# Expert network in pairs of 128-slot tiles, the up weights as stationary operand, loops per expert

## The chip, the cores and the metric

The kernel runs on one core of a Trainium2 chip. The metric is the device time of one execution in microseconds, the median of several runs. A profiled execution has its own time and a span, from its first to its last instruction.

## What is computed

A cross-attention layer and then a mixture of experts, over 4 x 512 tokens of width 256; only the second part is touched. Cut to it:

```python
x = x + xattn(layernorm(x), ctx_1024, ...)          # 16 heads, 64 context rows per batch
xf = layernorm(x).reshape(-1, 256)
probs = softmax(xf @ router_w + router_b)           # 8 experts
top_w, top_idx = top_k(probs, 2)
comb = sum(top_w[..., None] * one_hot(top_idx, 8), axis=1)
for e in range(8):
    h = gelu(xf @ expert_up[e].T)                   # 256 -> 1024, exact gelu
    output += comb[:, e:e+1] * (h @ expert_down[e].T)
x = x + output
```

## The kernel before

Everything is float32. Where a product must keep float32's accuracy, each operand is split into a high part (float32r) and a low part, and three matmuls are added up in PSUM: high x high, high x low, low x high (helper `three`, lines 1110 to 1114).

The engines run programs of their own, joined by semaphores that are written out by hand; the order of the work is the order of the code. The attention works batch by batch. At its end the router has written a 264-column row per token (256 normalised values and 8 gates) to the DRAM tensor `rows`, the attention's result is in `out`, and `slot` holds, for each expert, the token numbers in 16 columns of 128 slots; columns that are not filled point to 128 spare rows of zeros. VectorE then works out a table with one word per tile (lines 981 to 1032): which column a tile takes, which of two weight buffers, whether the next expert's weights are to be split in it. An expert has at least two tiles.

One tile of 128 slots goes like this:

- POOL (`gather`, `add`, lines 431 to 455): reads the tile's column from the table, copies that column of `slot` into an index tile, and gathers 128 rows into one of two places of `xr` (ring of two); later copies the column again and adds the tile's result `y` to `out` with an accumulating indirect transfer. A one-element addition (`settle`, L415) stands ahead of each transfer. In the loop the order is gather of tile t+2, add of t-1, gather of t+3, add of t.
- TensorE (`tile`, lines 1407 to 1421): transposes x (2 matmuls, L1361, after the gather), down product of the tile before (L1391, L1392), eight transposes of the activation h (L1369), and the up product of the next tile (`three`, L1112 to L1114, into bankC). In the up product the activation is stationary and the up weights move, 512 columns a matmul, so h comes out with slots on partitions and must be transposed for the down product. In the down product the transposed h is stationary, and high and low down weights move side by side, 512 columns, then the low part of h with 256.
- ScalarE: gelu out of PSUM (L636), high parts of x (L627) and of the transposed h (L632), the scaled second half of the result (L641), and the high parts of the next expert's weights (L649, L653).
- VectorE: low parts of x (L1041), of the transposed h (L1047) and of the weights (L1065, L1070), the gate column (L1039), and the result (L1054).
- SP: loads the raw weights of expert e (2 MB, L327 and L329) when VectorE has split those of expert e-1; the weights of experts 0 and 1 are loaded and split during the attention. Two buffers hold split weights, one holds raw ones (`raw`, which is `xall`).

The weights of the next expert are split in the second tile of an expert. On TensorE, the wait for the next tile's gather stands ahead of the down product of the tile before.

## Time and profile before

| | |
|---|---|
| median of 3 runs | 500.32 us (497.16 to 500.60) |
| the profiled execution's own time | 500.65 us |
| its span | 498.7 us |
| TensorE busy / weight loads | 408.6 us (82%) / 326.2 us (65%) |
| VectorE, ScalarE, POOL busy | 250.0, 193.7, 197.4 us |
| mean granted TensorE clock | 0.888 of full speed |

Matmuls are pipelined: a matmul's own duration holds its latency, so the distance from one start to the next is the price of one in a run of them. Times in a timeline count from the start of the span. "idle before" names what ended an engine's wait.

### The profile page before, as it was taken

The numbers are of one execution on the slowest core, as the hardware profiler recorded it, in microseconds if no ns is written. First come the engines' busy times: TensorE is split into PE (matmuls) and PEld (weight loads), VectorE is DVE, ScalarE is ACT, GpSimd is POOL, SyncE is SP. The second block draws the span as 40 slices with busy tenths as digits, with TensorE's granted clock in tenths as the row PEclk, the third lists the DMA queues.
The fourth block names the chain that finished last, engine by engine and source line by source line (L and its number), as shares of the span: only waits on it lengthen the run. The fifth ranks groups of instructions, "written<-read, shape, count | busy, mean of one in ns | idle before, by whom it ended". The sixth has DMA issues, their size and how long they took to land.

```text
span 498.7 us, 9385 instructions
## 1 busy us (share of the span) xinstructions
PE 408.6 (82%) x2138; PEld 326.2 (65%) x2139; DVE 250.0 (50%) x678; ACT 193.7 (39%) x355; POOL 197.4 (40%) x281
## 2 busy tenths in 40 slices
PE   3896879769786864389999797979888899999980
PEld 2664667556564452278888685868777788888870
DVE  3385667895888535623336135352626237323330
ACT  2353445332332222034447254443536347443430
POOL 2525455150515001224555256262535255555541
PEclk9798999897897756589999799897989799999996
DMA  8602013010300101612223425252434222222221
GB/s 295 228 2 84 1 43 123 7 42 0 127 14 30 44 0 43 223 33 28 40 43 66 167 43 187 46 180 41 152 80 147 80 37 43 43 43 35 40 39 14
DMA packets 21199, 36.54 MB, mean 73 GB/s; under 512 B 2560, under 2 KB 15360, under 8 KB 21184
## 3 DMA queue, kind: packets, MB, share of 16 engines
q1 hardware_dynamic: 14176, 26.50, 15.0%
q0 software_dynamic: 7008, 9.86, 11.8%
q8 instruction: 7, 0.11, 0.1%
q14 instruction: 8, 0.07, 0.0%
HBM read 27.11 MB, written 9.24 MB: 73 GB/s over the span
## 4 chain that ended last, share of the span: by engine, by line
PE 58%; DVE 12%; issue 10%; DMA 9%; POOL 4%; ACT 4%; POOLq 1%; ACTq 1%; DVEq 0%; SPq 0%
PE bankC L1391 11%; PE bankC L1112 7%; PE bankC L1114 7%; PE bankC L1113 7%; DMA xr<-rows,idx_g 7%; PE bankC L1392 5%; PE bankB L1369 4%; PE bankA L1361 2%; PE bankA L1201 2%; PE bankM L1288 2%; POOL idx_g L437 1%; PE bankB L1112 1%; PE bankB L1202 1%; DVE put L890 1%; POOL rstd L343 1%
## 5 line engine op out<-in xcount | busy, mean ns | idle before, releaser
L1391 PE MATMUL bankC<-dn_w,q_h 128*128 x288 | 114.0, 430 | 1.2 <-DVE q_l L1047 1.2
L1392 PE MATMUL bankC<-dn_w,q_l 128*128 x288 | 84.7, 294 | 0.0
L1391 PEld LDWEIGHTS bankC<-dn_w,q_h 128*128 128x128 f32 x288 | 58.9, 205 | 13.9 <-issue 1.4
L454 POOL DMA_INDIRECT out<-x2T,idx_s x36 | 58.0, 1611 | 21.5 <-issue 21.5
L1112 PE MATMUL bankC<-up_w,xnT_h 128*128 (+1 forms) x144 | 60.9, 423 | 0.9 <-DVE xnT_l L1041 0.9
L1392 PEld LDWEIGHTS bankC<-dn_w,q_l 128*128 128x128 f32 x288 | 58.9, 205 | 0.0
L1054 DVE SCALAR_TENSOR_TENSOR x2T<-bankC,gate,x2T 128x256 f32<-128x256 f32 x36 | 17.4, 483 | 82.0 <-ACT x2T L641 72.2
L1114 PE MATMUL bankC<-up_w,xnT_l 128*128 (+1 forms) x144 | 57.6, 400 | 0.0
L1113 PE MATMUL bankC<-up_w,xnT_h 128*128 (+1 forms) x144 | 57.3, 398 | 0.0
L636 ACT ACTIVATE raw<-bankC 128x512 f32<-128x512 f32 x72 | 43.1, 599 | 24.7 <-PE bankC L1114 24.7
L443 POOL DMA_INDIRECT xr<-rows,idx_g x38 | 42.5, 1117 | 23.5 <-issue 23.5
L415 POOL TENSOR_TENSOR prime<-prime 1x1 f32<-1x1 f32 x74 | 13.6, 183 | 92.2 <-DVE x2T L1054 80.0
L1047 DVE TENSOR_TENSOR q_l<-bankB,q_h 128x512 fp32r<-128x512 f32 x72 | 46.1, 680 | 0.8 <-ACT q_h L632 0.7
L641 ACT ACTIVATE x2T<-bankC,gate 128x256 f32<-128x256 f32 x36 | 17.0, 471 | 69.7 <-PE bankC L1392 69.7
L627 ACT ACTIVATE xnT_h<-bankA 128x256 fp32r<-128x256 f32 x37 | 14.3, 386 | 64.6 <-PE bankA L1361 64.6
L632 ACT ACTIVATE q_h<-bankB 128x512 fp32r<-128x512 f32 x72 | 38.9, 595 | 0.3 <-PE bankB L1369 0.3
L1369 PE MATMUL bankB<-cst,raw 128*128 128x128 f32 x288 | 37.6, 273 | 0.5 <-ACT raw L636 0.5
L1369 PEld LDWEIGHTS bankB<-cst,raw 128*128 128x128 f32 x288 | 33.0, 141 | 2.3 <-ACT raw L636 0.8
L437 POOL COPY idx_g<-slot 128x1 int32 (+1 forms) x38 | 28.6, 752 | 14.8 <-DVE slot L978 14.5
L343 POOL TENSOR_TENSOR rstd<-var,cst 128x2 f32<-128x2 f32 (+2 forms) x10 | 9.2, 916 | 58.0 <-DVE var L794 50.7
L1041 DVE TENSOR_TENSOR xnT_l<-bankA,xnT_h 128x256 fp32r<-128x256 f32 x37 | 15.6, 423 | 32.4 <-ACT xnT_h L627 32.4
L1114 PEld LDWEIGHTS bankC<-up_w,xnT_l 128*128 128x128 f32 x144 | 27.5, 191 | 6.7
(210 smaller groups left out, 771.6 us busy)
## 6 DMA issues: line engine op xcount, KB each, us to landing
xall<-up SPq DMA_DIRECT2D x6, 1024.0 KB, 5.3
xall<-down SPq DMA_DIRECT2D x6, 1024.0 KB, 7.8
rows<-xr SPq DMA_DIRECT2D x4, 528.0 KB, 3.4
raw<-up SPq DMA_DIRECT2D x4, 512.0 KB, 4.6
raw<-down SPq DMA_DIRECT2D x4, 512.0 KB, 6.1
out<-xall SPq DMA_DIRECT2D x4, 512.0 KB, 2.8
xall<-x SPq DMA_DIRECT2D x1, 1536.0 KB, 8.3
cst<-const SPq DMA_DIRECT2D x1, 640.0 KB, 8.3
```

Source lines behind the costliest of these rows:

```text
L437: g.tensor_copy(idx_g[:, ring:ring + 1], slot[:, bass.ds(col, 1)]).then_inc(g_gi, 1)
L443: g.indirect_dma_start(xr[:, ring, :], None, rows, bass.IndirectOffsetOnAxis(idx_g[:, ring:ring + 1], 0), bounds_check=T + P - 1).then_inc ...
L454: g.indirect_dma_start(out, bass.IndirectOffsetOnAxis(idx_s[:, 0:1], 0), y, None, bounds_check=T + P - 1, compute_op=ALU.add).then_inc(d_a ...
L632: a.activation(hT_h[:, n * 512:(n + 1) * 512], bankB[n][:, :], ACT.Identity).then_inc(a_fhT, 1)
L636: a.activation(hbuf[:, n * 512:(n + 1) * 512], bankC[:, n, :], ACT.Gelu).then_inc(a_gelu, 1)
L1047: v.tensor_tensor(hT_l[:, o], bankB[n][:, :], hT_h[:, o].bitcast(F32), ALU.subtract)\
L1112: mm(out_, left_h, right_h, start=first, stop=False)
L1113: mm(out_, left_h, right_l, start=False, stop=False)
L1114: return mm(out_, left_l, right_h, start=False, stop=last)
L1369: last = nc.tensor.transpose(bankB[n][:, m * P:(m + 1) * P], hbuf[:, o:o + P], ident)
L1391: mm(bankC[:, 2, :], hT_h[:, o], wd, start=(m == 0), stop=False)
L1392: last = mm(bankC[:, 2, 0:D], hT_l[:, o], wd[:, 0:D], start=False, stop=(m == KF - 1))
```

## The change

The expert network is written anew; the attention stays but for the places of some buffers.

- The unit of work is a pair of tiles of one expert (256 slots), or a single tile where an expert's number of tiles is odd. The table of tiles is gone: VectorE writes the number of tiles per expert and the number of units before each expert, and every engine runs a loop over experts (`every_expert`: expert 0, three passes of two experts, expert 7). In it the first unit is always a pair; a loop over seven possible later units (`UNITS` is 8) holds an If for a pair and for a single.
- In the up product the weights are stationary (128 hidden units at a time, 8 groups) and x moves: 256 columns in a pair, 128 in a single. h comes out with hidden units on partitions, and its transposes go. In the down product h is stationary, and the high down weights, the low ones and, with the low part of h, the high ones again move, 256 columns each, into one bank per tile of the pair (`bankB`).
- ScalarE writes gelu from three banks of PSUM into `hbuf`; VectorE splits it from SBUF (`h_split`: a copy, then a subtraction). ScalarE alone writes the result, scaled by the gate; it then waits for the adds of the unit before.
- POOL copies two columns of `slot` at once, and issues gather, add, gather, add for the two halves: in the call for unit n the adds are those of unit n-2. The index copy for adds moves to VectorE (`address`). Every unit gathers and adds two halves, also a single, whose second half points to spare rows. One call more and two adds follow the last unit. The second add of a unit waits for the first.
- The next expert's weights are split in the first pair of an expert, in eight pieces of 512 columns instead of four of 1024.
- The three transfers that fill spare rows with zeros move from SP's queue to POOL's, ahead of POOL's first reciprocal root. The activation table for gelu is loaded when VectorE has cleared `y`.

```diff
+        def every_expert(eng, expert):
+            expert(0, 0, None)
+            with eng.Fori(0, NE // 2 - 1) as i:
+                expert(2 * i + 1, 1, 0)
+                expert(2 * i + 2, 0, 1)
+            expert(NE - 1, 1, None)
+
+        def later_units(eng, tiles, pair, single):
+            with eng.Fori(1, UNITS) as u:
+                with eng.If(tiles > 2 * u):
+                    with eng.If(tiles > 2 * u + 1):
+                        pair(u)
+                    with eng.Else():
+                        single(u)
...
@@ sync
-                    sp.wait_ge(v_wlo, 8 + 4 * (e - 2))
+                    sp.wait_ge(v_wlo, 16 + 8 * (e - 2))
@@ gpsimd
+            def address(n, col):
+                if not (isinstance(n, int) and n == 0):
+                    pool.wait_ge(d_gather, 32 * n)
+                    settle(2)
+                g.tensor_copy(idx_g[:, :], slot[:, bass.ds(col, 2)]).then_inc(g_gi, 1)
+
+            def gather(n, t):
+                if t == 0:
+                    pool.wait_ge(g_gi, n + 1)
+                    if not (isinstance(n, int) and n == 0):
+                        pool.wait_ge(p_fxT, n)
+                        pool.wait_ge(v_gate, n)
+                    settle(4)
+                g.indirect_dma_start(xr[:, t, :], None, rows, bass.IndirectOffsetOnAxis(idx_g[:, t:t + 1], 0),
+                                     bounds_check=T + P - 1).then_inc(d_gather, 16)
+
+            def add(n, t, mark=8):
+                if t == 0:
+                    pool.wait_ge(v_si, n)
+                pool.wait_ge(d_add, 32 * n + 16 + 16 * t)
+                pool.wait_ge(a_y, 2 * n + 1 + t)
+                settle(mark + t)
+                g.indirect_dma_start(out, bass.IndirectOffsetOnAxis(idx_s[:, t:t + 1], 0), y[:, t, :], None,
                                      bounds_check=T + P - 1, compute_op=ALU.add).then_inc(d_add, 16)
+            def gather_and_add(n, col):
+                address(n, col)
+                for t in range(2):
+                    gather(n, t)
+                    add(n, t)
...
+            units = units_before(pool, NE)
+            gather_and_add(units, SPARE)
+            for t in range(2):
+                add(units + 1, t, 6)
+            pool.wait_ge(d_add, 32 * units + 80)
@@ scalar
+                def result(n, t, inc):
+                    act.wait_ge(p_dn, 2 * n + t + inc)
+                    act.wait_ge(v_gate, n + 1)
+                    act.wait_ge(d_add, 32 * n + 80)
+                    a.activation(y[:, t, :], bankB[t][:, 0:D], ACT.Identity, scale=gate_of(n, t))\
+                        .then_inc(a_y, inc)
+
+                def pair(u, ahead=None):
+                    n = before + u
+                    gelu(n, 0, 1)
+                    gelu(n, 1, 1)
+                    if ahead is not None:
+                        weights_high(e + 1, ahead, (0,))
+                    gelu(n, 2, 1)
+                    if ahead is not None:
+                        weights_high(e + 1, ahead, (1,))
+                    gelu(n, 3, 1)
+                    x_high_f(n + 1)
+                    if ahead is not None:
+                        weights_high(e + 1, ahead, range(2, 8))
+                    result(n, 0, 1)
+                    result(n, 1, 1)
@@ vector
+            def x_low_f(n):
+                first = isinstance(n, int) and n == 0
+                dve.wait_ge(a_fxT, n + 1)
+                v.tensor_tensor(xT_l, bankA[:, 0, :], xT_h.bitcast(F32), ALU.subtract).then_inc(v_fxT, 1)
+                dve.wait_ge(d_gather, 32 * (n + 1))
+                if not first:
+                    dve.wait_ge(a_y, 2 * n + 2)
+                v.tensor_copy(gate_slot(n), xr[:, 0:2, D:XROW]).then_inc(v_gate, 1)
+
+            def h_split(n, b, inc):
+                o = slice(b * 512, (b + 1) * 512)
+                dve.wait_ge(a_gelu, 4 * n + inc * (b + 1))
+                v.tensor_copy(hT_h[:, o], hbuf[:, o]).then_inc(v_fhh, inc)
+                dve.wait_ge(v_fhh, 4 * n + inc * (b + 1))
+                v.tensor_tensor(hT_l[:, o], hbuf[:, o], hT_h[:, o].bitcast(F32), ALU.subtract).then_inc(v_fhT, inc)
...
+                def address(n, u):
+                    dve.wait_ge(d_add, 32 * n + 80)
+                    v.tensor_copy(idx_s[:, :], slot[:, bass.ds(e * COLS + 2 * u, 2)]).then_inc(v_si, 1)
+
+                def pair(u, ahead=None):
+                    n = before + u
+                    h_split(n, 0, 1)
+                    h_split(n, 1, 1)
+                    if ahead is not None:
+                        weights_low(e + 1, ahead, (0,))
+                    h_split(n, 2, 1)
+                    if ahead is not None:
+                        weights_low(e + 1, ahead, (1,))
+                    h_split(n, 3, 1)
+                    x_low_f(n + 1)
+                    if ahead is not None:
+                        weights_low(e + 1, ahead, range(2, 8))
+                    address(n, u)
@@ tensor
+            def up_product(buf, m, out_, width):
+                for k in range(KD):
+                    o = slice(k * W2, k * W2 + width)
+                    w = slice(m * P, (m + 1) * P)
+                    last = three(out_, up_w[:, 0, buf, k, w], up_w[:, 1, buf, k, w], xT_h[:, o], xT_l[:, o],
+                                 k == 0, k == KD - 1)
+                return last
+
+            def down_product(buf, m, t, width):
+                h = slice(m * width + t * P, m * width + (t + 1) * P)
+                out_ = bankB[t][:, 0:D]
+                mm(out_, hT_h[:, h], dn_w[:, buf, m, 0, :], start=(m == 0), stop=False)
+                mm(out_, hT_h[:, h], dn_w[:, buf, m, 1, :], start=False, stop=False)
+                return mm(out_, hT_l[:, h], dn_w[:, buf, m, 0, :], start=False, stop=(m == KF - 1))
...
+                def pair(u):
+                    n = before + u
+                    pe.wait_ge(v_fxT, n + 1)
+                    for m in range(KF):
+                        if m == 6:
+                            pe.wait_ge(a_gelu, 4 * n + 1)
+                        last = up_product(buf, m, bankC[:, m // 2 % 3, (m % 2) * W2:(m % 2 + 1) * W2], W2)
+                        if m % 2:
+                            last.then_inc(p_up, 1)
+                    x_turn_f(n + 1)
+                    pe.wait_ge(a_y, 2 * n + 4)
+                    for m in range(KF):
+                        if m % 2 == 0:
+                            pe.wait_ge(v_fhT, 4 * n + m // 2 + 1)
+                        for t in range(2):
+                            last = down_product(buf, m, t, W2)
+                            if m == KF - 1:
+                                last.then_inc(p_dn, 1)
```

## Rows read from the trace of the kernel before

**Rows 1.** The page, chain that ended last, share of the span by engine.
```profile
PE 58%; DVE 12%; issue 10%; DMA 9%; POOL 4%; ACT 4%; POOLq 1%; ACTq 1%; DVEq 0%; SPq 0%
```

**Rows 2.** Windows: us; busy us (count) of PE, PEld, DVE, ACT, POOL; clock; DMA share; GB/s.
```profile
225.00:250.00 25.00, 25.00 (x144) 21.50 (x143) 9.12 (x20) 11.76 (x24) 12.66 (x22) 1.00 0.23 36
...
275.00:300.00 25.00, 21.93 (x112) 18.59 (x111) 7.14 (x16) 10.24 (x20) 10.03 (x17) 0.86 0.34 93
```

**Rows 3.** Timeline of TensorE in a full window: start us, us, instruction.
```profile
231.54 1.04 PE L1369 MATMUL bankB<-cst,raw 128*128 128x128 f32 x8
232.33 0.48 PE L1112 MATMUL bankC<-up_w,xnT_h 128*128 x1
...
239.01 0.48 PE L1112 MATMUL bankC<-up_w,xnT_h 128*128 x1
```

**Rows 4.** Timeline of TensorE, the start of the expert network.
```profile
211.30 0.66 PE L1361 MATMUL bankA<-cst,xr 128*128 128x128 f32 x2 [2.60 <-DMA xr<-rows,idx_g]
212.89 0.80 PE L1112 MATMUL bankC<-up_w,xnT_h 128*128 128x512 f32 x1 [0.93 <-DVE xnT_l L1041]
```

**Rows 5.** Timeline of TensorE, its last matmul.
```profile
485.71 0.28 PE L1392 MATMUL bankC<-dn_w,q_l 128*128 x1
```

**Rows 6.** Waits of the expert network: us in total, times, longest.
```profile
PE bankA L1361 <- DMA xr<-rows,idx_g: 16.7, 5, 3.5
```

**Rows 7.** Timeline of all engines around the first of these waits.
```profile
267.61 0.48 DVE L1054 SCALAR_TENSOR_TENSOR x2T<-bankC,gate,x2T 128x256 f32<-128x256 f32 x1
...
269.02 1.61 POOL L454 DMA_INDIRECT out<-x2T,idx_s  x1 [0.60 <-issue]
...
270.20 1.40 POOL L437 COPY idx_g<-slot 128x1 int32 x1
...
270.35 1.22 DVE L1065 TENSOR_TENSOR dn_w<-xall,dn_w 128x1024 f32 x1
...
272.02 0.47 SPq L329 DMA_DIRECT2D xall<-down  x1
...
272.60 1.12 POOL L443 DMA_INDIRECT xr<-rows,idx_g  x1 [0.59 <-issue]
...
278.67 0.69 PE L1361 MATMUL bankA<-cst,xr 128*128 128x128 f32 x2 [3.07 <-DMA xr<-rows,idx_g]
...
279.80 0.63 PE L1391 MATMUL bankC<-dn_w,q_h 128*128 x1
...
280.44 0.63 PE L1391 MATMUL bankC<-dn_w,q_h 128*128 x1
```

**Rows 8.** Line L443, the gathers.
```profile
DMA to landing us min/median/max: 2.8/2.9/6.5
```

**Rows 9.** Timeline of TensorE in the attention: after an idle, and the output projection.
```profile
133.72 0.50 PE L1112 MATMUL bankC<-kbd_h,q_h 128*128 128x512 f32 x1 [2.52 <-DVE q_l L734]
...
134.81 0.63 PE L1112 MATMUL bankC<-kbd_h,q_h 128*128 128x512 f32 x1
...
143.57 0.28 PE L1113 MATMUL bankB<-we_l,at_h 128*128 128x256 f32 x1
...
146.16 0.28 PE L1114 MATMUL bankB<-we_h,at_l 128*128 128x256 f32 x1
```

**Rows 10.** The page, a queue, and groups with busy us and mean ns.
```profile
q8 instruction: 7, 0.11, 0.1%
...
L636 ACT ACTIVATE raw<-bankC 128x512 f32<-128x512 f32 x72 | 43.1, 599 | 24.7 <-PE bankC L1114 24.7
...
L641 ACT ACTIVATE x2T<-bankC,gate 128x256 f32<-128x256 f32 x36 | 17.0, 471 | 69.7 <-PE bankC L1392 69.7
```

**Rows 11.** Chain in order of time at the end: start us, us, what.
```profile
483.15 3.81 DMA out<-x2T,idx_s
...
488.44 1.54 POOL out L454
```

**Rows 12.** Timeline of POOL, the start of the run.
```profile
6.33 1.04 POOL L343 TENSOR_TENSOR rstd<-var,cst 128x4 f32<-128x4 f32 x1 [4.30 <-DVE var L709]
```

More of the change, by code:

```diff
@@ L91, in constants @@
             part("densel").reshape(P, 2, 32)[h * S:(h + 1) * S, k, 2 * k + h] = 1
-    part("tile")[:] = p[:, None]
-    part("tile2")[:] = p[:, None] - 2
     part("step")[:] = P * np.arange(1, COLS)
-    part("flip")[:] = [0] + [1 if e % 2 else -1 for e in range(1, NE)]
     part("token")[:] = P * np.arange(NTOK) + p[:, None] - T
@@ L412, in _, with settle @@
             low01(0)
[L413 to L415 removed]
+            def settle(n):
+                g.tensor_tensor(spot[0:1, n:n + 1], prime[0:1, 3:4], prime[0:1, 3:4], ALU.add)
             with pool.Fori(1, B) as i:
@@ new lines, in _, with expert, unit @@
+            address(0, 0)
+            gather(0, 0)
+            gather(0, 1)
+            pool.wait_ge(v_tab, 1)
+            def expert(e, buf, prep):
+                tiles, before = tiles_of(pool, e), units_before(pool, e)
+                def unit(u):
+                    gather_and_add(before + u, e * COLS + 2 * u)
+                if not (isinstance(e, int) and e == 0):
+                    unit(0)
+                later_units(pool, tiles, unit, unit)
+            every_expert(pool, expert)
@@ L677, in _, with expert, gate_of, single @@
-            tile(1)
-            with act.Fori(1, NT // 2) as u:
-                t = 2 * u
-                with act.If(nt > t):
-                    tile(t)
-                    with act.If(nt > t + 1):
-                        tile(t + 1)
-                        with act.If(nt < t + 3):
-                            low_part(t + 1)
-                    with act.Else():
-                        low_part(t)
+            def expert(e, buf, prep):
+                tiles, before = tiles_of(act, e), units_before(act, e)
+                def gate_of(n, t):
+                    return gate_flat[:, bass.ds((n % 2) * 2 * NE + t * NE + e, 1)]
+                def result(n, t, inc):
[19 more added lines that the diff above has]
+                    result(n, 1, 1)
+                def single(u):
+                    n = before + u
+                    gelu(n, 0, 2)
+                    gelu(n, 1, 2)
+                    x_high_f(n + 1)
+                    result(n, 0, 2)
+                pair(0, prep)
+                later_units(act, tiles, pair, single)
@@ L689, in _ @@
+            gate_flat = gate[:, :, :, :].rearrange("p r t e -> p (r t e)")
+            every_expert(act, expert)
         @block.vector
@@ L1093, in _, with expert, single @@
-            tile(1, 0, 1)
-            with dve.Fori(1, NT // 2) as u:
-                t = 2 * u
-                with dve.If(nt > t):
-                    tile(t, 1, u)
-                    with dve.If(nt > t + 1):
-                        tile(t + 1, 0, u + 1)
-                        with dve.If(nt < t + 3):
-                            result(t + 1)
-                    with dve.Else():
-                        result(t)
+            def expert(e, buf, prep):
+                tiles, before = tiles_of(dve, e), units_before(dve, e)
+                def address(n, u):
[15 more added lines that the diff above has]
+                    address(n, u)
+                def single(u):
+                    n = before + u
+                    h_split(n, 0, 2)
+                    h_split(n, 1, 2)
+                    x_low_f(n + 1)
+                    address(n, u)
+                pair(0, prep)
+                later_units(dve, tiles, pair, single)
@@ L1105, in _ @@
+            every_expert(dve, expert)
         @block.tensor
@@ L1441 @@
+            every_expert(pe, expert)
 def kernel(**inputs):
```

393 lines of the change are left out of this document (110 added, 283 removed).

## The prediction

> **What bounds the kernel now.** First the chain of work that ended last: TensorE holds 58% of it, transfers that land 9% [rows 1]. Then busy time in windows. The expert network begins near 213 us; there TensorE is busy without a gap in windows such as 225 to 250, while in others it drops to some 21.9 of 25 us and the granted clock from 1.00 to 0.86 [rows 2]. So two limits alternate. In a full window the timeline of TensorE gives the period: from the first up product of one tile to that of the next is 239.01 - 232.33 = 6.68 us [rows 3]. With 36 tiles that is 36 x 6.68 = 240.5 us. The stage takes from the first up product at 212.89 [rows 4] to the last down product's end at 485.71 + 0.28 = 485.99 [rows 5], 273.1 us. The missing 32.6 us are the other limit: the view of waits has TensorE's transpose of x waiting for gathers, 16.7 us in 5 waits [rows 6], and the timeline of one of them shows why [rows 7]. While the next expert's weights are split (VectorE, 270.35) a result comes late (267.61), the add into out follows, then the index copy, then the gather at 272.60, just after SP has sent for 2 MB of weights (272.02 is the second half). It lands 6 us after its issue; the median is 2.9 [rows 8]. TensorE idles 3.07 us, and afterwards a down step takes 0.64 us (279.80 to 280.44). Such a step moves 512 + 256 columns, and 256 columns cost 0.118 us at full clock [rows 9], so it should take 0.35: the clock is at its lower level (1.2 GHz) for that stretch. There are five of these, 6.5 us each.
>
> **What goes away on TensorE.** The router's choice, worked out from the reference and its inputs, gives the eight experts 731, 448, 269, 328, 382, 536, 553 and 849 slots: 6, 4, 3, 3, 3, 5, 5 and 7 tiles, 36 in all, hence 15 pairs and 6 singles (21 units). The eight transposes of the activation go: 1.04 us a tile with one latency of 0.27, so a pitch of 0.11 us [rows 3]. Columns streamed by the products stay the same for a pair, but each matmul now moves 256 and loads its own 128x128 weights. That form is in the trace: the output projection, 22 steps from 143.57 to 146.16, 0.118 us each [rows 9]. A pair is 48 up + 48 down + 4 transposes = 96 x 0.118 + 4 x 0.11 = 11.8 us, against 13.36 before. A single moves only 128 columns in its 48 up matmuls. I price those at the transposes' 0.11 us, the nearest row with 128 columns and a 128x128 load for each; the bounds are half of 0.118 (if columns alone counted) and 0.118. A single is then 48 x 0.11 + 0.44 + 24 x 0.118 = 8.55 us, against 6.68. Sum: 15 x 11.8 + 6 x 8.55 = 228 us, 12 under the 240.5.
>
> **What is put on the path.** POOL now runs, for unit n: gather of its first half, add of the first half of unit n-2, gather of its second half, add of the second half. The second gather is thus queued behind an add that waits for the down product of unit n-2. TensorE issues up(n-1) right after that down product, and right after up(n-1) the transposes of x for unit n, which need both gathers. Take T as the start of up(n-1). ScalarE's result is done at about T + 0.55 (0.47 us [rows 10] and a hop). From a result's end to the add's start are 268.09 to 269.02 = 0.93 us; the add holds POOL 1.61 us [rows 7]; the gather lands 2.9 us after its issue [rows 8]. With 0.2 us of hops the transposes can start at T + 6.2. Up takes 5.66 us in a pair and 5.28 in a single, so each pair waits 0.55 us and each single 0.9: 15 x 0.55 + 6 x 0.9 = 13.7 us. The bounds are 0.3 us a unit (no hop at all) and 1.1 (0.6 us of issue between the two transfers, as the add has after a settle [rows 7]).
>
> After a single it is worse. Its result waits until both adds of the unit before are complete. They are serial: the first starts at T + 1.5 and takes 3.81 us [rows 11], the second starts 0.9 us later and takes the same, T + 10.0. The single's down product ends near T + 9.6, so its result is at T + 10.6; POOL, after the first gather of the next unit, sends the add at about 12, and the chain above runs 1.3 us late (bounds 0.8 and 2.2, the upper if the loop's end and two register loads on POOL aren't hidden). Five singles have a successor: 6.5 us.
>
> **The weight loads stay.** The load of expert e+2 still goes out when VectorE has split expert e+1, now in the first pair of e. In that pair each of four banks takes VectorE a copy (no row; 0.35 to 0.6 us, the upper being half of a subtraction of twice the width, 1.22 [rows 7]) and a subtraction (0.6), then come x's low part and six of the eight weight pieces, 0.6 us each. The last bank's gelu (0.60 us [rows 10]) ends near T + 6.6, T now being that pair's start, so the split ends at T + 12.5 to 13.7: right where the next add and second gather go out (T + 14 and T + 16). The gather meets the load, as now: 6 us instead of 2.9. TensorE then idles about 3.4 us, and the clock falls, for after an idle of 2.52 us a matmul already showed 0.63 us instead of 0.50 [rows 9]. About 2.9 us for the landing and 2.2 for the slow stretch (8 x (0.64 - 0.35) = 2.3 now) make 5 us, bounds 3 and 6.5; five of them 25 us.
>
> **Both ends of the stage.** The first transposes must wait for two gathers, the second issued at least 1.1 us after the first [rows 7]; before, one was enough, at 211.30 [rows 4]. Two more transposes at the low clock (0.22 each) and two passes of 512 instead of 256 columns (0.2 + 0.25) bring the first up product 2.0 us later than 212.89; half of its first 3.2 us is lost to the clock, 1.6. At the end the last result waits for the adds of the unit before (1.0 us), and then its two adds run one after the other, 2 x (0.93 + 3.81): together 10.4 us after the last product where 6.3 us (485.99 to 488.44 + 3.81) are enough now [rows 11], so 4.1 more. The shorter table gives nothing: the first transposes wait for the gather, not for it [rows 4]. The zero fills that move from SP to POOL stand where POOL waits 4.30 us for the first variance [rows 12]; three transfers at 1.61 us use 4.8, and TensorE, which then still projects keys, hides the half microsecond too much. If it didn't, 0.5 us. VectorE's and ScalarE's other work, some 6 us a pair, is hidden under 12 us; if a split came 4 us late, down's last quarter would wait.
>
> **The sum.** Stage: 228 + 13.7 + 6.5 + 25 + 1.6 = 274.8 against 273.1, +1.7. With 2.0 and 4.1, +7.8. The profiled execution is 500.65 us (span 498.7), 0.33 over the median of 500.32. 500.65 + 7.8 gives **508.5 us**. With every term at its low bound the sum gives 488, with every term at its high bound 532.
>
> **Rivals.** *The gathers are in time (faster).* If the second gather is sent before T + 2.7, transposes start when up ends, the period is TensorE's own 11.8 us, and a load costs some 2 us, not 5. The stage is 228 + 1.6 + 10 = 239.6, 33.5 us less, with both ends 473; where only part of that holds, up to 495. For it: the margin is 0.55 us of 6.2. Against: every term of that chain is a row, and none shrinks. Chance 0.25.
>
> *VectorE keeps POOL from its work (slower).* The index copy took 1.40 us when VectorE's subtraction with two operands in SBUF ran (270.35 + 1.22 = 271.57, the copy's end 271.60) [rows 7]. All h work on VectorE now reads SBUF only, 8 instructions a pair, the first from T + 2.4, while POOL issues the second gather. One of 0.6 us in the way of each unit costs 21 x 0.6 = 13 us: 522. Against: the 1.61 us of the add didn't grow under the same subtraction. Chance 0.13. The Trainium skill, SBUF — State Buffer, section "Who interferes with whom", says that a VectorE copy in a two-port mode shuts GpSimd out for its whole length, and that transfers issued by GpSimd then wait for their descriptors, which speaks against the new copies. The trace agrees for the index copy (1.40 us) and has no such copy beside a transfer.
>
> *Code comes late (slower).* TensorE gets four copies of an expert, each with two pair bodies and one single body, and per expert up to six empty passes that jump over them. Now the larger instruction queue brings 7 packets, 0.11 MB [rows 10], in all, though the tile loop makes 17 full passes. If each of eight expert changes waited for one transfer of 2.9 us, that is 23 us: 532. It decides from one stalled jump per expert on. Against: TensorE has work queued when the jump comes. Chance 0.12. The Trainium skill, Runtime: NRT & Kernel Launch, section "Instruction fetch mechanics", says that a taken branch beyond the fetched window stalls for a fetch. The trace's constant 6.68 us from tile to tile shows no such stall so far.
>
> **How the numbers follow.** The forecast, 500 to 518 as its own range, has 0.50, and the three rivals 0.25, 0.13 and 0.12. About 1% (5 us) is what a measurement of this kernel can tell from no change: faster than 495.3 is the first rival, 0.25; within 1%, to 505.3, is the forecast's lower part, 0.25; slower 0.50. The range of 8 in 10 leaves out the lower half of the faster rival and the tail of the slow ones: 486 to 530.
>
> **What would show it.** Right: 0.118 us from start to start in up and down of a pair; TensorE's transposes of x waiting for the gather in nearly every unit, 0.3 to 1.1 us; five waits of about 3 us with a lower clock behind each; two serial adds at the end. Wrong: transposes of x right behind up (first rival); POOL transfers longer than 1.61 and 1.12 us, or settles that wait for VectorE (second); more than some 15 packets of instructions, and TensorE idle at an expert's first product with its operands ready (third); 128-column matmuls at 0.06 us, though a single would then wait for its gather all the same.

## The result

The changed kernel takes 539.46 us (median of 10 runs, 538.14 to 542.46), the kernel before 499.78 us (median of 10 beside it): ratio 1.080, 95% interval 1.076 to 1.084. The forecast was 508.5 us with a range of 486 to 530. The kernel got slower, as was held likeliest; the time is some 31 us beyond the forecast, and outside the range. The profiled execution has a span of 539.8 us against 498.7.

The page of the kernel after: busy time, the chain's shares and two instruction queues, against [rows 1] and the queue in [rows 10].

```profile
PE 415.7 (77%) x2727; PEld 367.9 (68%) x2728; DVE 269.7 (50%) x689; ACT 162.7 (30%) x292; POOL 209.5 (39%) x259
...
q8 instruction: 14, 0.23, 0.2%
...
PE 37%; issue 20%; DVE 16%; DMA 14%; POOL 5%; ACT 3%; POOLq 2%; DVEq 1%; SPq 0%; ACTq 0%
```

TensorE's share of the chain fell from 58% to 37%, and "issue", time in which an engine waits for nothing that the profile shows, doubled from 10% to 20%. The view of TensorE's waits in the expert network says where (us in total, times, longest); [rows 6] is its counterpart.

```profile
PE bankC L1100 <- issue: 25.7, 7, 4.7
PE bankA L1351 <- DMA xr<-rows,idx_g: 22.3, 13, 3.7
```

The second line is what the forecast was about. The first stands nowhere in its sum: seven times, at the first up product of each expert but the first, TensorE sits idle with its operands ready. The timeline of TensorE at the first of them, and further on in the same up product:

```profile
254.65 0.28 PE L1366 MATMUL bankB<-dn_w,qk_h 128*128 128x256 f32 x1
254.76 0.28 PE L1367 MATMUL bankB<-dn_w,qk_l 128*128 128x256 f32 x1
258.84 0.58 PE L1100 MATMUL bankC<-xnT_h,up_w 128*128 128x256 f32 x1 [3.80 <-issue]
259.22 0.42 PE L1101 MATMUL bankC<-xnT_l,up_w 128*128 128x256 f32 x1
259.43 0.41 PE L1102 MATMUL bankC<-xnT_h,up_w 128*128 128x256 f32 x1
...
265.52 0.28 PE L1100 MATMUL bankC<-xnT_h,up_w 128*128 128x256 f32 x1
265.64 0.28 PE L1101 MATMUL bankC<-xnT_l,up_w 128*128 128x256 f32 x1
```

Two things are to be seen. The idle time of 3.80 us, and behind it a pitch of 0.21 us (259.22 to 259.43) where the same matmuls later have 0.12 (265.52 to 265.64). The windows view of the up product behind this idle and behind the shortest of the seven has the granted clock (the column before the last two) at 0.64 and 0.76, so in part of each the clock was at its lower level, 1.2 GHz:

```profile
258.84:267.19 8.35, 8.35 (x47) 8.35 (x48) 3.31 (x7) 2.83 (x5) 2.79 (x5) 0.64 0.30 48
360.29:367.47 7.18, 7.18 (x47) 7.18 (x48) 2.98 (x6) 2.81 (x5) 3.47 (x4) 0.76 0.39 55
```

An expert's first 48 up matmuls take, from the first start to the last, 8.35, 8.30, 7.22, 7.18, 8.40, 8.30 and 7.02 us at these seven places, 5.57 in an undisturbed pair. That is 54.8 - 7 x 5.57 = 15.8 us more. The experts' starts thus cost 25.7 + 15.8 = 41.5 us in all, some 6 us each.

The stage goes from 216.16 to 525.01 us. The windows view of just that stretch (us; busy us and count of PE, PEld, DVE, ACT, POOL; clock; DMA share; GB/s):

```profile
216.16:525.01 308.85, 260.86 (x1956) 256.97 (x1956) 128.99 (x254) 94.91 (x176) 136.28 (x187) 0.89 0.31 71
```

Busy 260.86 and the waits of 25.7 + 22.3 make 308.9, so nothing else is idle. The forecast for this stage was 274.8.

### The profile page after: what moved, and what is told of

The parts are those of the page before. It is cut to its first block, busy times and chain, and to the rows that moved or that the text cites. A ratio compares the mean times of both kernels' runs of the same rounds, so it can differ in the third digit from the quotient of the medians.

```text
span 539.8 us, 9462 instructions
## 1 busy us (share of the span) xinstructions
PE 415.7 (77%) x2727; PEld 367.9 (68%) x2728; DVE 269.7 (50%) x689; ACT 162.7 (30%) x292; POOL 209.5 (39%) x259
## 3 DMA queue, kind: packets, MB, share of 16 engines
q0 software_dynamic: 8576, 11.99, 13.2%
## 4 chain that ended last, share of the span: by engine, by line
PE 37%; issue 20%; DVE 16%; DMA 14%; POOL 5%; ACT 3%; POOLq 2%; DVEq 1%; SPq 0%; ACTq 0%
DMA xr<-rows,idx_g 7%; DMA out<-x2T,idx_s 6%; PE bankC L1100 6%; PE bankC L1101 5%; PE bankC L1102 5%; PE bankB L1365 2%; PE bankB L1366 2%; PE bankB L1367 2%; DVE dn_w L1045 2%; DVE up_w L1049 2%; PE bankM L1276 2%; PE bankA L1351 2%; PE bankA L1189 1%; PE bankB L1100 1%; POOL rstd L350 1%
## 5 line engine op out<-in xcount | busy, mean ns | idle before, releaser
L1100 PE MATMUL bankC<-xnT_h,up_w 128*128 128x256 f32 (+1 forms) x336 | 102.7, 306 | 27.2 <-issue 25.7
L1101 PE MATMUL bankC<-xnT_l,up_w 128*128 128x256 f32 (+1 forms) x336 | 101.7, 303 | 0.0
L1102 PE MATMUL bankC<-xnT_h,up_w 128*128 128x256 f32 (+1 forms) x336 | 101.4, 302 | 0.0
L1034 DVE CAST qk_h<-raw 128x512 fp32r<-128x512 f32 x72 | 32.4, 449 | 134.7 <-ACT raw L660 134.3
L1100 PEld LDWEIGHTS bankC<-xnT_h,up_w 128*128 128x128 f32 x336 | 72.1, 215 | 29.0 <-issue 29.0
L1365 PE MATMUL bankB<-dn_w,qk_h 128*128 128x256 f32 x288 | 86.9, 302 | 0.0
L1367 PE MATMUL bankB<-dn_w,qk_l 128*128 128x256 f32 x288 | 84.6, 294 | 0.0
L1366 PE MATMUL bankB<-dn_w,qk_h 128*128 128x256 f32 x288 | 84.6, 294 | 0.0
L462 POOL DMA_INDIRECT out<-x2T,idx_s x44 | 70.8, 1609 | 24.0 <-issue 24.0
L1101 PEld LDWEIGHTS bankC<-xnT_l,up_w 128*128 128x128 f32 x336 | 72.1, 215 | 0.0
L1102 PEld LDWEIGHTS bankC<-xnT_h,up_w 128*128 128x128 f32 x336 | 71.8, 214 | 0.0
L1365 PEld LDWEIGHTS bankB<-dn_w,qk_h 128*128 128x128 f32 x288 | 58.7, 204 | 0.0
L1366 PEld LDWEIGHTS bankB<-dn_w,qk_h 128*128 128x128 f32 x288 | 58.3, 203 | 0.0
L1367 PEld LDWEIGHTS bankB<-dn_w,qk_l 128*128 128x128 f32 x288 | 58.0, 202 | 0.0
L452 POOL DMA_INDIRECT xr<-rows,idx_g x44 | 49.0, 1114 | 18.2 <-issue 16.4
L1036 DVE TENSOR_TENSOR qk_l<-raw,qk_h 128x512 fp32r<-128x512 f32 x72 | 49.8, 692 | 3.3
L1351 PE MATMUL bankA<-cst,xr 128*128 128x128 f32 x88 | 16.7, 322 | 28.4 <-DMA xr<-rows,idx_g 28.4
L1100 PE MATMUL bankC<-qk_h 128*128 128x512 f32 x64 | 29.3, 458 | 9.1 <-DVE qk_l L753 6.2
L1351 PEld LDWEIGHTS bankA<-cst,xr 128*128 128x128 f32 x88 | 11.3, 161 | 30.9 <-DMA xr<-rows,idx_g 30.9
## 6 DMA issues: line engine op xcount, KB each, us to landing
xall<-x SPq DMA_DIRECT2D x1, 1536.0 KB, 10.4
```

What stands on the lines that cost most here:

```text
L452: g.indirect_dma_start(xr[:, t, :], None, rows, bass.IndirectOffsetOnAxis(idx_g[:, t:t + 1], 0), bounds_check=T + P - 1).then_inc(d_gather ...
L462: g.indirect_dma_start(out, bass.IndirectOffsetOnAxis(idx_s[:, t:t + 1], 0), y[:, t, :], None, bounds_check=T + P - 1, compute_op=ALU.add) ...
L1034: v.tensor_copy(hT_h[:, o], hbuf[:, o]).then_inc(v_fhh, inc)
L1036: v.tensor_tensor(hT_l[:, o], hbuf[:, o], hT_h[:, o].bitcast(F32), ALU.subtract).then_inc(v_fhT, inc)
L1100: mm(out_, left_h, right_h, start=first, stop=False)
L1101: mm(out_, left_h, right_l, start=False, stop=False)
```

## The experiments

All the variants below start from the kernel after; the time of each stands beside its ratio to the kernel before, measured on the same chip, with the 95% interval.

| variant | us | ratio to before |
|---|---|---|
| after | 539.46 | 1.080 (1.076 to 1.084) |
| loops cut at 4, all engines | 510.02 | 1.020 (1.013 to 1.027) |
| loops cut at 4, all but TensorE | 539.51 | 1.081 (1.071 to 1.091) |
| TensorE's count loads doubled | 551.08 | 1.100 (1.091 to 1.108) |
| TensorE written out | 522.45 | 1.046 (1.039 to 1.054) |
| all engines written out | 498.74 | 0.998 (0.995 to 1.001) |
| loop ends at the true number of units | 503.79 | 1.008 (1.004 to 1.012) |
| the same, small weight loads | 486.04 | 0.969 (0.964 to 0.975) |
| both gathers ahead of the adds | 516.59 | 1.035 (1.027 to 1.042) |
| the same, loops cut at 4 | 493.34 | 0.987 (0.981 to 0.994) |
| the same, guard and second loop | 519.15 | 1.039 (1.032 to 1.046) |
| gathers first, all written out | 484.26 | 0.969 (0.962 to 0.977) |
| gathers first, true bound | 488.61 | 0.979 (0.970 to 0.987) |

### What makes TensorE idle at an expert's start

Line numbers in the rows of a variant are its own; L1100 to L1102 of after are the up products, L1351 the turns of x. Three theories: (A) the empty passes of the loop over later units, (B) the two loads of the expert's counts, (C) code that comes late at a jump. The first run cuts the loop short.

```diff
-            with eng.Fori(1, UNITS) as u:
+            with eng.Fori(1, 4) as u:
```

> The loop over an expert's later units runs to 4 in place of 8 on every engine, so each expert leaves 4 empty passes less (of 5 or 6). This is right only for tile counts up to 8, which these inputs have. The trace of after has TensorE idle 25.7 us in 7 times at an expert's first product, each with a slow stretch behind it. If the empty passes make that idle time (theory A), two thirds to four fifths of it go, with the slow stretches that shorten: 18 to 30 us, so 510 to 522. If it is the two loads of the counts (theory B) or the fetch of code at a jump (theory C), nothing changes: 537 to 541.

510.02 us, 29.4 less: A. The waits of TensorE in this run:

```profile
PE bankA L1351 <- DMA xr<-rows,idx_g: 25.7, 17, 3.9
PE bankC L1100 <- issue: 3.9, 6, 1.5
```

The idle starts went from 25.7 to 3.9 us. The first two give the price of a pass. Behind expert 0 (3 units) there are 5 empty passes in after and 1 here, behind expert 1 (2 units) 6 and 2. In after the two starts have 3.80 and 4.67 us; the timeline of TensorE in this run has there:

```profile
254.03 0.38 PE L1100 MATMUL bankC<-xnT_h,up_w 128*128 128x256 f32 x1 [0.84 <-issue]
...
284.55 0.38 PE L1100 MATMUL bankC<-xnT_h,up_w 128*128 128x256 f32 x1 [1.51 <-issue]
```

(3.80 - 0.84) / 4 = 0.74 us a pass; (4.67 - 1.51) / 4 = 0.79. Two later runs with both gathers first, with and without the cut, give 0.73 to 0.76 behind each of experts 0 to 4, and 0.56 behind 5 and 6. Five passes at 0.75 make 3.75 of the 3.80: here hardly anything of them is hidden under matmuls that TensorE has still to do. Behind experts 2, 3 and 4 six passes would make 4.5 us, and the idle times are 4.32, 2.75 and 3.36. The last down product took longer there the shorter the idle time behind it, 4.56, 5.63 and 5.39 us with the transposes, at a granted clock of 0.67, 0.52 and 0.55, so a part of the passes seems to be hidden under it.

Instruction packets stay at 14, so against C there is already this: the same code is fetched, and the idle time is gone. The trace of after says more. The DMA view of its stretch from 322 to 440 us, in which four of the seven idle starts end (329.08, 360.29, 391.91 and 436.41), lists all queues that moved anything (packets, MB, share), and no instruction queue is among them:

```profile
q0 software_dynamic: 3072, 4.26, 21.2%
q1 hardware_dynamic: 1632, 6.29, 14.4%
```

No transfer of code can have held TensorE at these four. The Trainium skill, Advanced Engine Details and Errata, section "Control Flow Timing", gives a compare-and-branch some 108 ns and a plain branch some 51; an estimate from these with two compares and one branch is 0.27 us a pass. The measured 0.74 to 0.79 decides. How a pass's time divides between the compare, the register work and the jump isn't shown.

Is it TensorE's own loop, or that of an engine that feeds it? The counter-test cuts the loop on POOL, ScalarE and VectorE and leaves TensorE's:

```diff
-            with eng.Fori(1, UNITS) as u:
+            with eng.Fori(1, UNITS if id(eng) in whole else 4) as u:
```

with `whole` holding TensorE alone.

> The loop is cut at 4 on POOL, ScalarE and VectorE alone; TensorE keeps its loop to 8. If TensorE's own empty passes make the 25.7 us of idle starts, they stay and the others' passes were hidden behind them: 530 to 539. If POOL's or ScalarE's passes held TensorE, a part goes: 515 to 529.

539.51 us: no change at all, and the idle starts stay.

```profile
PE bankC L1102 <- issue: 26.2, 7, 4.7
```

The others' empty passes are hidden as long as TensorE's are there. They are not when TensorE's go, as the next run shows, in which TensorE alone is written out: with the counts 6, 4, 3, 3, 3, 5, 5, 7 as constants its `every_expert` and `later_units` become plain Python loops, and its loads return these constants.

> TensorE's program alone is written out for this input's tile counts (6, 4, 3, 3, 3, 5, 5, 7): no loads, no loops, no branches on TensorE; the other engines keep theirs. Right for this input only. If anything in TensorE's own boundary (loads, empty passes, branches, jumps) makes the idle time, all 25.7 us go and most of the slow stretches behind them (7 times about 2 us): 497 to 515, unless the other engines' boundaries are next and give a part back. If code comes late in any order, because the straight program is longer than the looped one, the idle time stays or spreads over more places: 535 or more.

522.45 us, 17.0 less, and less than cutting all loops gave, though TensorE has no boundary left. It missed the expected 497 to 515. The waits say what came in its place:

```profile
PE bankA L1366 <- DMA xr<-rows,idx_g: 33.8, 14, 6.2
PE bankC L1115 <- ACT raw L675: 7.8, 7, 1.5
```

The waits for gathers grow (22.3 to 33.8 us) and ScalarE's gelu is late seven times, once per expert. POOL, too, has idle time by issue in this run, at its own changes of expert:

```profile
POOL spot L437 <- issue: 21.3, 8, 3.8
```

At one of them POOL is idle for 3.78 us up to 266.45, and the next gather leaves at 268.38, 13.5 us behind the start of the up product of expert 1's first pair. So the next run writes out all four engines:

> All four engines written out for this input's counts (no loads, loops, branches on any), gathers as in after. With TensorE alone written out the time was 522.5, and gather waits beside the weight loads grew from about 3.4 to 4.8 to 6.2 us; if POOL's, ScalarE's and VectorE's own empty passes were the cause, these waits come back to 3.0 to 3.7 and the time falls below that of the short loops (510.0) by the loads and last passes left there (TensorE's idle starts of 3.9 us, and about 0.7 us of loads): 498 to 508. If the other engines' boundaries don't matter: 520 or more.

498.74 us, as expected; the gather waits are back at 23.8 us and TensorE's waits for ScalarE are gone. So is POOL's idle time by issue at the changes of expert, and the same gather leaves 10.0 us behind that start. That is the kernel before to within 1% (0.995 to 1.001).

Theory B, two more loads on TensorE per expert:

```diff
+                tiles_of(pe, e)
+                units_before(pe, e)
                 tiles, before = tiles_of(pe, e), units_before(pe, e)
```

> TensorE alone loads each expert's two counts twice over: four loads where two stood, nothing else changed. If the loads make the idle time at an expert's start (theory B: 25.7 us in 7, so up to 3.7 us for two), it doubles: 15 to 26 us more, 555 to 566. If the empty passes (A) or the fetch (C) make it, the two loads cost little: 539 to 545.

551.08 us, 11.6 more, between the two theories. The idle starts grew to 33.4 us:

```profile
PE bankC L1100 <- issue: 33.4, 7, 6.0
```

(33.4 - 25.7) / 7 = 1.1 us for two loads that stand behind the passes. So B has a price, but a pass's worth or two, not the whole; the run lies below what theory B had expected. The true bound settles it: the loop ends at the expert's own number of units, right for any counts, with the two loads still there.

```diff
-            with eng.Fori(1, UNITS) as u:
-                with eng.If(tiles > 2 * u):
-                    with eng.If(tiles > 2 * u + 1):
-                        pair(u)
-                    with eng.Else():
-                        single(u)
+            with eng.Fori(1, (tiles + 1) // 2) as u:
+                with eng.If(tiles > 2 * u + 1):
+                    pair(u)
+                with eng.Else():
+                    single(u)
```

> The loop over an expert's later units ends at its own number of units, (tiles + 1) // 2 in a register, on all engines: no empty pass at all, right for any counts, no code twice. Gathers as in after. If empty passes are the price (theory A: cutting the loop at 4 gave 29.4 us for 32 passes less on each engine), the 11 that were left go too: 0 to 6 us below 510.0, so 503 to 510. If a register's bound costs as much as passes do, or the code comes late at the shorter loop: 512 or more.

503.79 us. TensorE now waits for gathers alone (by issue no more than 0.13 us, once):

```profile
PE bankA L1350 <- DMA xr<-rows,idx_g: 26.1, 20, 3.1
```

and the stage, in the windows view with the columns as above, takes 274.05 us:

```profile
214.22:488.27 274.05, 247.68 (x1956) 243.21 (x1956) 130.13 (x254) 95.50 (x176) 140.53 (x187) 0.94 0.35 80
```

Busy time fell by 13.2 us with the same 1956 matmuls, idle by 21.6; the clock is 0.94 instead of 0.89. With the empty passes out, the change brings nothing: 0.4 to 1.2% slower than before.

### The gathers' place and the weight loads

POOL issues both gathers of a unit before the two adds:

```diff
-                for t in range(2):
-                    gather(n, t)
-                    add(n, t)
+                gather(n, 0)
+                gather(n, 1)
+                add(n, 0)
+                add(n, 1)
```

> POOL issues both gathers of the next unit before the two adds of the unit before, where the second gather stood behind an add. By the forecast's step (the second gather is late by its place behind the add) the short waits before the turns of x go: the trace of after has them at 5.2 us in 8 (0.33 to 1.03 each), and the five waits of 3.0 to 3.7 us that fall together with a weight load become shorter by the add's 2.5 us each: 5 to 18 us less, 521 to 534. If the wait is the gather's own landing in a weight load, and the short ones are all that goes: 533 to 536. If the adds, now later, hold TensorE back in place: no gain, 538 or more.

516.59 us, 22.9 less, more than expected. The gather waits went from 22.3 us in 13 to 5.4 in 2, those beside a weight load included; the idle starts stayed, and grew from 25.7 to 30.2 us. Neither of the two waits left stands beside a weight load: at the longer, POOL's own change of expert (2.75 us by issue) comes ahead of the gathers.

```profile
PE bankC L1101 <- issue: 30.2, 7, 5.3
PE bankA L1352 <- DMA xr<-rows,idx_g: 5.4, 2, 4.6
```

Together with the loops cut at 4:

> Both changes that made after faster, together: loops over later units to 4 in place of 8, and both gathers ahead of the adds. Alone they gave 29.4 and 22.9 us of 539.5. If they take away different waits (empty passes; the second gather's place), they add up: 539.5 - 29.4 - 22.9 = 487, range 483 to 491. If part of the gathers' gain lay in the same idle time, or the later adds (a result waited 8.0 us for one at 314.37 in the run with the gathers first, beside TensorE's idle boundary) now hold TensorE up: 492 to 500.

493.34 us, beyond the expected 483 to 491: the two gains don't quite add up. TensorE now waits for ScalarE's gelu, as the rival in that expectation had it:

```profile
PE bankC L1101 <- ACT raw L661: 7.4, 4, 3.5
```

With the true bound:

> The same with both gathers ahead of the adds. The short loop with this order had 493.3, all written out had 484.3; TensorE's idle starts by issue in the former sum to 10.9 us in 7. Without empty passes 486 to 492, faster than the kernel before by 1.5 to 2.7 per cent. If its idle starts are no empty passes but the last of the adds and ScalarE's late gelu (2.44 and 3.50 us there), it stays at 493.

488.61 us, the best general version, 2.1% faster than the kernel before (1.3 to 3.0%). What was expected against it shows as well: TensorE's waits now read

```profile
PE bankC L1100 <- ACT raw L660: 11.7, 5, 3.6
PE bankC L1100 <- issue: 2.4, 4, 0.8
PE bankA L1351 <- DMA xr<-rows,idx_g: 1.8, 1, 1.8
```

and ScalarE's timeline at the longest of them:

```profile
307.97 0.47 ACT L676 ACTIVATE x2T<-bankB,gate 128x256 f32<-128x256 f32 x1 [9.00 <-DMA out<-x2T,idx_s]
309.87 1.08 ACT L660 ACTIVATE raw<-bankC 128x512 f32<-128x512 f32 x2 [1.43 <-issue]
```

A result waits 9.00 us for the adds of the unit before, and the next expert's first gelu is queued behind it on ScalarE; TensorE, whose bank isn't free, waits until 310.52. The gather's wait became, for the most part, an add's; the 1.43 us by issue ahead of the gelu are ScalarE's own change of expert. All written out, with the gathers first:

> All engines written out for this input's counts, and both gathers ahead of the adds: what is left of the design without loops. If it is all boundary and gather order, it lies 3 to 10 us below the run with short loops and the gathers first: 478 to 488. If the weight loads and the adds behind each other set the pace then, no better than that run.

484.26 us, as expected, another 4.4 us less. The waits for ScalarE and by issue are gone, and waits for gathers came back:

```profile
PE bankA L1370 <- DMA xr<-rows,idx_g: 10.9, 4, 4.6
```

At the longest of them the gathers leave at 313.91 and 315.32, just as SP sends for the next weights (313.63 and 314.05), and the transposes start at 322.05.

What the five long gather waits owe to the weight load was tried on the true bound with the gathers in their old place, by a transfer of an eighth of the width. The kernel leaves out the rest of the weights of experts 2 to 7, so it prices the transfer and is no version to use:

```diff
-                sp.dma_start(raw[:, 0:2048].rearrange("p (h n) -> p h n", h=2), up[2 * e:2 * e + 2].rearrange("h p n -> p h n"))\
+                sp.dma_start(raw[:, 0:2048].rearrange("p (h n) -> p h n", h=2)[:, :, 0:128],
+                             up[2 * e:2 * e + 2].rearrange("h p n -> p h n")[:, :, 0:128])\
```

and the same for `down`.

> The kernel with the true loop bound and the gathers as in after, but SyncE brings only 128 of each 1024 columns of the weights of experts 2 to 7 (the rest of the buffer keeps old values, so the output of those experts is not the reference's; all splits, products, gathers and adds run as before). If the five waits of 2.5 to 3.1 us (14.2 us in all) come from gathers that share the DMA engines with the weight load, as the forecast has it with 5 us each, slow stretch included, they shrink to the regular 0.5 to 1.2 us: 10 to 20 us below 503.8, so 484 to 494. If they come from POOL's and VectorE's longer unit 0 (the weight halves) and not from the transfer, the time stays at 500 to 505.

486.04 us, 17.7 less. All 20 gather waits are short now, and the stage's window has a clock of 0.99:

```profile
PE bankA L1352 <- DMA xr<-rows,idx_g: 15.9, 20, 1.4
```

```profile
215.74:468.86 253.12, 236.60 (x1956) 231.57 (x1956) 130.51 (x254) 95.48 (x176) 140.39 (x187) 0.99 0.30 50
```

The transfer it is, not the split of the weights on VectorE and ScalarE, which ran unchanged. A long wait beside a load takes both, the load under way and a gather sent just then. Without the load (this run) all long waits are gone. With the gathers first they are gone in the runs with loops, but not for good: in the run written out the gathers meet the load again.

### Where code does come late

The guarded version was meant as a general form of the loops cut at 4: a second loop from 4 to 8, with its own copy of the two unit bodies, behind one branch on more than 8 tiles. No expert here takes it.

```diff
...
+            units(1, 4)
+            with eng.If(tiles > 8):
+                units(4, UNITS)
```

> The same, but right for any counts: the loop over later units runs to 4, and a second loop from 4 to 8 stands behind one branch on more than 8 tiles. One branch per expert and engine more than with the loop cut short: at most an empty pass's price (29.4 us over 32 passes, 0.9 each), so 0 to 8 us above that run. If code length counts (the theory that code comes late), since the program's loop bodies are now twice as many, more than 8 us above it.

519.15 us, 25.8 above its twin of 493.34, far more than a branch. The queue's row on the page:

```profile
q8 instruction: 40, 0.66, 0.5%
```

and the timeline of TensorE at the starts of experts 3 and 5:

```profile
317.27 0.58 PE L1106 MATMUL bankC<-xnT_h,up_w 128*128 128x256 f32 x1 [10.57 <-issue]
...
377.74 0.58 PE L1106 MATMUL bankC<-xnT_h,up_w 128*128 128x256 f32 x1 [10.94 <-issue]
```

26 more instruction packets, and idle starts of 10.57 and 10.94 us at just the two places where the loop over two experts jumps back to its beginning; the other five have 1.27 to 4.74. TensorE's body of that loop has about 1100 matmuls and weight loads in after (two experts of two pairs and a single: 2 x (2 x 200 + 152)) and about 1810 here. In the DMA view, the stretch of each of the two long stalls (306.7 to 317.3 and 366.8 to 377.8) has four packets of code:

```profile
q8 instruction: 4, 0.07, 3.2%
```

So C is real, with a price of its own, and it didn't act in after: there the same jumps back (to experts 3 and 5) show 4.32 and 3.36 us, no more than the other starts. By the Trainium skill, Runtime: NRT & Kernel Launch, section "Instruction fetch mechanics", a taken branch whose target is outside the fetched window waits for a fetch; the trace of this variant agrees, with 26 packets and 21.5 us, and that of after shows that a jump back over a body of some 1100 matmuls and weight loads doesn't yet do so. Where between the two the limit lies was not tried. Packets alone cost nothing that shows: the run written out on all engines has 20, and no idle by issue on TensorE.

## Why the prediction was wrong

**The step that failed.** Under "Code comes late" the prediction saw the "up to six empty passes that jump over them", priced them only by the code that a jump might fetch (2.9 us an expert, 23 in all), and dismissed even that because "TensorE has work queued when the jump comes"; the sum has nothing for them. The runs show in its place 0.74 to 0.79 us of TensorE's own loop per empty pass, five or six passes behind each expert and for the most part unhidden: 25.7 us, where 39 passes at 0.75 would make 29. Of the two signs named for this rival one came (TensorE idle at an expert's first product with its operands ready), the other didn't (more than some 15 packets; there are 14): cutting the passes removes the idle time with the same code fetched.

**What it didn't carry on.** The slow clock that the prediction counted behind a weight load's idle (2.2 us) came behind each of the seven starts too, 1.4 to 2.8 us each, 15.8 in all. That makes the 41.5 us.

**What was luck.** That the kernel got slower at all, as forecast, is for the most part the work of a term that the sum lacks: after takes 39.7 us more than the kernel before, the run with the true bound only 4.7 more than its own measurement of that kernel, where 7.8 were forecast. And the stage of 274.05 us in that run against 274.8 is in part two errors that cancel: the regular gather waits are 8.3 us smaller than forecast, while some 9 us stand in no term, the seams and the slow clock below.

**The terms, one by one.** In after, TensorE's idle at an expert's start gives POOL time to catch up, and none of the seven first pairs behind it waits for a gather, so the regular waits shrink there; the true bound shows them as the prediction meant them.

| term | forecast | after | true bound |
|---|---|---|---|
| stage | 274.8 | 308.9 | 274.05 |
| expert starts, with slow stretch | 0 | 41.5 | none |
| regular gather waits and those after a single | 13.7 + 6.5 | 5.2 | 11.9 |
| weight loads, with slow stretch | 25 | 17.1 + 10.0 | 14.2 + 9.0 |
| first up product, cold | 1.6 | 2.0 | 1.6 |

- *Matmul prices* held: 0.1185 us from start to start with 256 columns (0.118 forecast), 0.1106 with 128 (0.11). A pair that waits for nothing takes 11.82 to 11.83 us from start to start in the run with the gathers first (11.8 forecast). One that waits for its gather costs some 0.2 us more than the wait itself: 490.13 to 502.68 less a wait of 0.51 is 12.04. Over the 20 waits with the true bound these seams make some 4 us, which the sum lacks.
- *The second gather behind the add* held nearly to the hundredth in its sum. The chain of unit 1, with T = 230.00, in POOL's timeline:

```profile
231.25 1.60 POOL L462 DMA_INDIRECT out<-x2T,idx_s  x1 [0.60 <-issue]
233.16 1.19 POOL L452 DMA_INDIRECT xr<-rows,idx_g  x1 [0.30 <-issue]
...
236.18 0.66 PE L1351 MATMUL bankA<-cst,xr 128*128 128x128 f32 x4 [0.33 <-DMA xr<-rows,idx_g]
```

  The transposes start at T + 6.18 (6.2 forecast). Its parts are less exact and cancel: the add leaves at T + 1.25 (1.48 forecast), and 0.30 us of issue that the sum lacks stand between it and the gather. In the run with the true bound, outside the weight loads, pairs wait 0.33 to 0.59 us (the very first 0.11) and singles 0.95 to 1.01, against 0.55 and 0.9. The delay behind a single was too big: 0.83 to 1.24 us of wait in all where 0.55 + 1.3 was forecast. Missing was a slow stretch behind two singles' waits of only 1.01 and 0.95 us: there the transposes and the down product took 4.61 and 4.74 us at a granted clock of 0.67 and 0.64, where 3.22 us is their time at full clock. That the chain is the cause is shown by moving the gather, which gave 22.9 us.
- *Weight loads*: 27.1 us in after, 23.2 with the true bound, 25 forecast. The smaller load gave 17.7 us back.
- *Ends*: the last result waits for adds one behind the other as forecast; the last add's transfer starts at 531.30 and with 3.8 us to land ends 10.1 us after the last product (10.4 forecast). The first up product came at 216.16, forecast 214.9; in the runs with this same front it varies from 213.6 to 216.3, so the difference of 1.3 us is within what runs differ by.

The span missed by 33.3 us (539.8 against 506.5): 34.1 in the stage, 1.3 at the start, and 2.0 the other way behind the stage.

**The rivals.** "The gathers are in time" would give 473 to 495: it isn't so in after, but the time comes there when the gathers are put first and the passes are gone (484 to 493). "VectorE keeps POOL from its work" doesn't show in the means of after: adds hold POOL 1609 ns on average (1611 before), gathers 1114 (1117). Only POOL's smallest instruction got longer, 284 ns on average against 183. The Trainium skill, SBUF — State Buffer, section "Who interferes with whom", on which that rival drew, has transfers issued by GpSimd wait for their descriptors; the two means here don't show it, though 72 VectorE copies run in this stage. In the run with the true bound, though, the mean add is 1667 ns, and five adds hold POOL 2.03 to 2.11 us, each with a copy and subtractions of VectorE beside it; that these lengthen it wasn't tried. TensorE's waits outside the weight loads are no longer in that run than was forecast. "Code comes late" decided by its place and one of its signs, with another mechanism than its own.

## What to carry to other kernels

A loop's empty passes are work of the sequencer: count them per engine, with a price from a trace, above all on the engine that sets the pace, and end the loop at its true bound in a register rather than skip inside it. An idle of 3 us on TensorE is to be priced with a slow stretch behind it, here 1.4 to 2.8 us each time, and not in step with the idle's length. When one engine's boundary is removed, the next one's appears (POOL's and ScalarE's here), so cut it on all; and a guard that copies a loop's body can cost as much as the passes that it saves (519.15 us with it, 516.59 with all passes left in).

## What the runs showed of the hardware

- An empty pass (one comparison, one jump over two unit bodies) costs TensorE 0.74 to 0.79 us; the part of the compare, the register and the jump in it wasn't tried apart.
- Two more register loads from SBUF behind such passes cost it 1.1 us of idle; in the run with the true bound, two stand at each expert's start, and there TensorE is idle by issue for no more than 0.13 us.
- A loop body grown from about 1100 to about 1810 of TensorE's matmuls and weight loads brought 26 instruction packets more and two stalls of 10.6 and 10.9 us at its jumps back, with four packets in each; over the shorter body the jumps back brought no packet at all.
- The clock was at its lower level for a part of the up product behind each of the seven idle starts of after, though the shortest lasted only 2.75 us: the 48 matmuls behind that one took 7.18 us instead of 5.57, at a granted clock of 0.76; the seven have 0.64 to 0.78. The idle's length alone doesn't tell when: in the run with the gathers first one start of 2.98 us kept a granted clock of 1.00 (its 48 matmuls took 5.78 us), and with the true bound waits of 0.95 and 1.01 us had a slow stretch behind them.

```profile
414.50:420.28 5.78, 5.78 (x48) 5.75 (x48) 1.23 (x4) 2.52 (x6) 3.14 (x4) 1.00 0.37 69
```
